# Block sums ahead of the rotations, x1 plus bias by POOL in the second phase, its forms loaded by ScalarE's queue, router's weight parts side by side

### Which function is being tuned?

```python
x = x + attn(cond(x, cond_128, ...), w_attn, w_proj, adapter_wte, gating)
# ffn on xf = conv(x):
base   = xf @ W_base.T + b_base
logits = xf @ W_router.T
rw, sel = top_k(logits, 2); rw = softmax(rw)
w    = einsum('tk,tke->te', rw, one_hot(sel, 8))
h    = einsum('td,erd->ter', xf, A)            # 8 experts of rank 16
lora = einsum('ter,te,eor->to', h, w, B) * 2
x = x + base + lora
```

### What does the change do?

The four block sums of a prepared part are made ahead of the unit's rotations, the low parts where they were. The store of the low parts goes first, and only it is waited for ahead of the next load. xn is no longer stored: the second phase reads x1 back into the buffer that also takes its result, and POOL adds the bias there, in the second phase. The second phase's forms are loaded by ScalarE's queue instead of SP's. The router's high and low weight parts lie side by side, so that one matmul of 272 columns multiplies the high activations by both; ScalarE copies the second half out and VectorE adds it to the first. The first phase's last three forms are loaded within the last attention unit.

```diff
-            def prep(k):
+            def prep_sums(k):
                 dve.wait_ge(prep_in, 32 * (k + 1))
...
                 take(T4, B21, T2, 4 * k + 3)
+            def prep_low(k):
                 for n, (s0, s1_, hi) in enumerate(...):
...
             def unit_step(g, u):
...
                     attend_softmax(n - 1)
+                if prep_at(n) is not None:
+                    prep_sums(prep_at(n))
                 rotate(K_, bK, kr, n, ((kbd_set, n),), n)
...
                 if prep_at(n) is not None:
-                    prep(prep_at(n))
+                    prep_low(prep_at(n))
...
             def store_prep(k):
-                sp.wait_ge(prep_out, 48 * (k + 1))
+                sp.wait_ge(prep_lo_out, 16 * (k + 1))
...
             def load_x(G, t):
+                p = 2 * (G % NJ) + t
                 if ffn(G):
-                    sp.wait_ge(xn_out[t], 16 * NJ)
+                    sp.wait_ge(x1_out[t], 16 * NJ)
+                    wait(sp, stored[t], 16 * (G - NJ))
+                    sp.dma_start(x1[:, t, :], x1_dram[p]).then_inc(x_in[t], 16)
+                    return
...
-            def keep(G, t):
-                sp.wait_ge(xn_set, 2 * G + t + 1)
-                sp.dma_start(xn_dram[2 * G + t], xn[:, t, :]).then_inc(xn_out[t], 16)
...
             def turn_group():
                 G = NJ - 1
                 put_aside(G - 1, 0)
                 put_aside(G - 1, 1)
-                load_form(1, 0)
-                keep(G - 1, 0)
-                load_form(1, 1)
-                keep(G - 1, 1)
-                load_form(1, 2)
-                load_form(1, 3)
                 spread(2)
-                load_form(1, 4)
                 spread(3)
-                load_form(1, 5)
                 put_aside(G, 0)
-                load_form(1, 6)
+                load_x(G + 1, 0)
                 put_aside(G, 1)
-                keep(G, 0)
-                load_x(G + 1, 0)
-                keep(G, 1)
                 load_x(G + 1, 1)

             def ffn_group(G):
                 if G > NJ:
+                    load_x(G, 0)
                     store_out(G - 1, 1)
-                if G < 2 * NJ - 1:
-                    load_x(G + 1, 1)
+                    load_x(G, 1)
                 if G < 2 * NJ - 2:
                     spread(2 * (G - NJ + 2))
                     spread(2 * (G - NJ + 2) + 1)
-                if G < 2 * NJ - 1:
-                    load_x(G + 1, 0)
                 store_out(G, 0)
...
             def add_bias(G, t):
-                if t == 0:
-                    pool.wait_ge(row1_set, 2 * G + 2)
-                else:
-                    pool.wait_ge(row2_set, G + 1)
-                wait(pool, xn_out[t], 16 * G)
+                pool.wait_ge(x_in[t], 16 * (G + 1))
+                if G > NJ and t == 0:
+                    pool.wait_ge(row1_set, 2 * G - 1)
+                if G > NJ and t == 1:
+                    pool.wait_ge(v2_set, G)
                 pool.tensor_tensor(xn[:, t, :]..., x1[:, t, :]..., bbase[:]..., ALU.add).then_inc(xn_set, 1)
...
-            for G in range(NJ):
+            for G in range(NJ, 2 * NJ):
                 for t in range(2):
                     add_bias(G, t)
...
             def hidden(G):
...
-                            for n, (a, w) in enumerate(split_passes(act_hi[f], act_lo[f], whhi, whlo)):
-                                mm = pe.matmul(bH[:, HIDDEN * t:HIDDEN * (t + 1)], a[:, c, :], w[:, KH * half + c, :],
+                            w = wh_both[:, KH * half + c, :, :]
+                            pe.matmul(bHT[:, t, 0:2 * HIDDEN], act_hi[f][:, c, :], w.rearrange("p s n -> p (s n)"),
...
+                            mm = pe.matmul(bHT[:, t, 0:HIDDEN], act_lo[f][:, c, :], w[:, 0, :],
...
+            def load_form(i):          # on ScalarE
+                act.wait_ge(prod, NPROD * (NJ - 1) + i + 1)
+                act.dma_start(wform[i][:].bitcast(F32), w_forms[1, WEIGHT_SLOT[i]]).then_inc(wform_in[i], 16)
...
                 if ffn(G):
+                    act.wait_ge(hidden_mm, j + 1)
+                    wait(act, hw_set, j)
+                    act.activation(hid[:], bHT[:, :, HIDDEN:2 * HIDDEN], ACT.Copy).then_inc(hid_lo, 1)
                     act.wait_ge(route, ROUTE_EXP + ROUTE_ALL * j)
...
             def router(G):
-                dve.wait_ge(hidden_mm, G - NJ + 1)
-                done(dve.tensor_copy(lg[:], logits))
+                dve.wait_ge(hid_lo, G - NJ + 1)
+                dve.tensor_tensor(hid[:], bHT[:, :, 0:HIDDEN], hid[:], ALU.add).then_inc(hid_set, 1)
```

More of the change, by code:

```diff
@@ L358, in mixing, with program @@
     return (Sync, clear, Tensor, Scalar, Vector), ctx_out, z_mm, z_sum, z_lo
-def program(nc, d, psum, z, zbase, y_dram, x1_dram, xn_dram, w_forms, ctx_dram, aggb_dram, weights, out):
+def program(nc, d, psum, z, zbase, y_dram, x1_dram, w_forms, ctx_dram, aggb_dram, weights, out):
     wst, whi, wlo, whi_f, w_first, w_in, w_hi, w_lo = weights
@@ L457, in program @@
         loraBhi = sb("loraBhi", [P, 3, HALF], F32R)
-        wh = sb("wh", [P, KC, HIDDEN])
-        whlo = at("whlo", wh.manual_sbuf_range[0], [P, KC, HIDDEN], F32R)
-        whhi = sb("whhi", [P, KC, HIDDEN], F32R)
+        wh = sb("wh", [P, KC, 2, HIDDEN])
+        wh_both = at("wh_both", wh.manual_sbuf_range[0], [P, KC, 2, HIDDEN], F32R)
         x8 = [x8, sb("x8_next", [P, 2 * CONV, L // PH + 1])]
         ctxb = [sb(f"ctxb{t}", [P, P]) for t in range(2)]
-        lg = sb("lg", [P, 2, NE])
+        hid = at("hid", adapters_at, [P, 2, HIDDEN])
         top = sb("top", [P, 2, 8])
@@ L480, in program @@
         prod_bank = (bA, bC, bD, bB, bA, bC, bB)
-        bConv, bH, bT = psum[:, 0:2 * 512], bank[2], bank[3]
+        bConv = psum[:, 0:2 * 512]
+        bHT = psum[:, 2 * 512:4 * 512].rearrange("p (t n) -> p t n", t=2)
+        HT = 512 - P
         consts = sem("a_consts")
@@ L533, in program @@
         prep_lo_set = sem("f_prep_lo")
-        prep_out = sem("f_prep_out")
+        prep_lo_out = sem("f_prep_lo_out")
+        prep_hi_out = sem("f_prep_hi_out")
         wform_in = [sem(f"f_wform_in{i}") for i in range(NPROD)]
@@ L558, in program @@
         x1_out = [sem(f"f_x1_out{t}") for t in range(2)]
-        xn_out = [sem(f"f_xn_out{t}") for t in range(2)]
         x8_in = [sem(f"f_x8_in{t}") for t in range(2)]
@@ L563, in program @@
         hidden_mm = sem("f_hidden_mm")
+        hid_lo = sem("f_hid_lo")
+        hid_set = sem("f_hid_set")
         route = sem("f_route")
@@ L671, in store_prep @@
             def store_prep(k):
+                gemm, c, h = prep_part(k)
                 sp.wait_ge(prep_lo_set, 3 * (k + 1))
-                gemm, c, h = prep_part(k)
-                for part, s0, s1, src in ((0, 0, 5, prep_hi), (0, 5, 7, prep_hi_two), (1, 0, 7, prep_lo)):
+                for done, part, s0, s1, src in ((prep_lo_out, 1, 0, 7, prep_lo), (prep_hi_out, 0, 0, 5, prep_hi),
+                                                (prep_hi_out, 0, 5, 7, prep_hi_two)):
                     sp.dma_start(w_forms[gemm, s0:s1, :, part, c, PREP * h:PREP * (h + 1)].rearrange("s p n -> p s n"),
-                                 src[:].bitcast(F32)).then_inc(prep_out, 16)
-                sp.wait_ge(prep_out, 48 * (k + 1))
[L679 to L682, removed]
+                                 src[:].bitcast(F32)).then_inc(done, 16)
+                sp.wait_ge(prep_lo_out, 16 * (k + 1))
+            def load_form(i):
+                sp.dma_start(wform[i][:].bitcast(F32), w_forms[0, WEIGHT_SLOT[i]]).then_inc(wform_in[i], 16)
             def load_y(G):
@@ L696, in load_x @@
                     wait(sp, v2_set, G)
-                p = 2 * (G % NJ) + t
-                rows = xn_dram[p] if ffn(G) else d["x"][2 * p:2 * p + 2].rearrange("b c l -> (b c) l")
-                sp.dma_start(x_of(G, t), rows).then_inc(x_in[t], 16)
+                sp.dma_start(xt[t][:], d["x"][2 * p:2 * p + 2].rearrange("b c l -> (b c) l")).then_inc(x_in[t], 16)
             def load_ctx(p):
@@ L708, in early @@
                     sp.wait_ge(mm_done[V_], NU * (NG - 1) + 1)
-                    load_form(0, 0)
-                    load_form(0, 1)
+                    load_form(0)
+                    load_form(1)
                 if u == 2:
                     sp.wait_ge(mm_done[V_], NU * (NG - 1) + 2)
-                    load_form(0, 2)
-                    load_form(0, 3)
+                    load_form(2)
+                    load_form(3)
                 if u == NU - 1:
                     sp.wait_ge(mm_done[V_], NU * NG - 1)
+                    sp.wait_ge(prep_hi_out, 32 * NPREP)
                     load_y(0)
@@ L728, in unit_step @@
                     early(u)
+                if n == NG * NU - 1:
+                    sp.wait_ge(mm_done[V_], NU * NG)
+                    for i in range(4, NPROD):
+                        load_form(i)
                 if not first(g, u):
@@ L734, in unit_step @@
                         sp.wait_ge(w_lo[x], g + 1)
```

(81 more changed lines are left out.)

8 lines of the change are left out of this document (1 added, 7 removed).

### What does the profiler show before the change?

How to read it: one execution, slowest core, us unless ns; L and a number is a source line. 1 busy time by engine, 2 the same in 40 slices (tenths; PEclk the granted TensorE clock), 3 DMA queues, 4 the chain that set the end, 5 groups by cost and what they waited for, 6 DMA issues and landing times.

```text
span 1244.2 us, 19823 instructions
## 1 busy us (share of the span) xinstructions
PE 1171.9 (94%) x7696; PEld 986.9 (79%) x7696; DVE 926.2 (74%) x1741; ACT 440.8 (35%) x807; POOL 59.4 (5%) x25
## 2 busy tenths in 40 slices
PE   7999999999999999999999999798999199999998
PEld 5988878878788788788788788677788188888887
DVE  5897787787797787778778788799996265665553
ACT  4443543544545444344454544222221011111110
POOL 1000000000000000000000000232332000000000
PEclk9999999999999999999999999899999599999999
DMA  7413132041041232222231587676579624334311
GB/s 235 133 51 128 26 119 94 26 153 60 28 152 64 75 101 86 72 82 86 85 112 43 186 323 283 231 217 205 186 257 346 231 89 105 107 89 107 106 39 64
DMA packets 101771, 161.09 MB, mean 129 GB/s; under 512 B 7578, under 2 KB 83886, under 8 KB 98990
## 3 DMA queue, kind: packets, MB, share of 16 engines
q1 hardware_dynamic: 101678, 159.82, 39.6%
HBM read 96.87 MB, written 62.93 MB: 128 GB/s over the span
## 4 chain that ended last, share of the span: by engine, by line
PE 81%; DVE 8%; DMA 5%; issue 3%; ACT 2%; SPq 0%; DVEq 0%; ACTq 0%
PE psum L930 41%; PE psum L999 16%; PE psum L1014 5%; PE psum L1028 3%; PE psum L913 3%; DMA f_raw<-y_scratch 2%; PE psum L260 2%; PE psum L882 2%; PE psum L898 2%; DMA xn_scratch<-f_xn 2%; PE psum L1045 2%; DVE f_x L1462 2%; PE psum L942 2%; PE psum L951 1%; PE psum L891 1%
## 5 line engine op out<-in xcount | busy, mean ns | idle before, releaser
L930 PE MATMUL psum<-z,w_hi 128*128 128x512 f32 x1536 | 483.6, 396 | 0.0
L930 PEld LDWEIGHTS psum<-z,w_hi 128*128 128x128 f32 x1536 | 284.4, 189 | 55.9
L930 PE MATMUL psum<-z,w_lo 128*128 128x512 f32 x768 | 301.3, 392 | 0.0
L999 PE MATMUL psum<-f_wform,f_act_hi 128*128 128x512 f32 x896 | 282.7, 397 | 12.3 <-DVE f_w L1448 6.8
L999 PEld LDWEIGHTS psum<-f_wform,f_act_hi 128*128 128x128 f32 x896 | 167.0, 190 | 50.2 <-issue 16.3
L999 PE MATMUL psum<-f_wform,f_act_lo 128*128 128x512 f32 x448 | 176.0, 393 | 0.0
L930 PEld LDWEIGHTS psum<-z,w_lo 128*128 128x128 f32 x768 | 145.0, 189 | 31.0
L1200 ACT ACTIVATE a_kbd<-a_kr 32x512 f32<-32x512 f32 x128 | 80.6, 630 | 234.1 <-DVE a_kr L1327 233.0
L999 PEld LDWEIGHTS psum<-f_wform,f_act_lo 128*128 128x128 f32 x448 | 85.1, 190 | 18.5
L854 POOL TENSOR_TENSOR f_xn<-f_x,_bbase 128x1024 f32<-128x1024 f32 x16 | 54.6, 3411 | 829.9 <-DVE f_x L1462 829.9
L1422 DVE TENSOR_TENSOR f_act_lo<-f_act_sum,f_act_hi 128x512 fp32r<-128x512 f32 x64 | 83.2, 1312 | 12.6 <-ACT f_act_hi L1181 12.5
(11 more groups left out here) (174 smaller groups left out, 1631.9 us busy)
## 6 DMA issues: line engine op xcount, KB each, us to landing
f_wform<-w_forms SPq DMA_DIRECT2D x14, 2048.0 KB, 14.2
w_forms<-f_prep_lo SPq DMA_DIRECT2D x16, 896.0 KB, 5.8
w_st<-in_wqkvT SPq DMA_DIRECT2D x7, 1536.0 KB, 7.0
w_forms<-f_prep_hi SPq DMA_DIRECT2D x16, 640.0 KB, 4.4
m_x<-in_x SPq DMA_DIRECT2D x16, 512.0 KB, 4.0
y_scratch<-a_ysb SPq DMA_DIRECT2D x32, 256.0 KB, 2.6
f_raw<-y_scratch SPq DMA_DIRECT2D x8, 1024.0 KB, 5.9
f_xt<-in_x SPq DMA_DIRECT2D x16, 512.0 KB, 4.8
```

The lines of the kernel that those rows point to most:

```text
L930: mm = pe.matmul(dst, w[:, c, x, :], zs, start=(c == 0 and i == 0), stop=(c == KC - 1 and i == 2))
L999: mm = pe.matmul(prod_bank[i][:], a[:, c, :], wform[i][:, w, c, :], start=(i < 4 and c == 0 and n == 0), stop=(c == KH - 1 and n == 2), sk ...
```

### How long did it take before?

| | before |
|---|---|
| time, median of 3 | 1239.93 us |
| profiled execution: its own time, and span | 1246.03 us, 1244.2 us |
| busy: PE, DVE, ACT, POOL | 1171.9, 926.2, 440.8, 59.4 us |
| POOL, x1 plus bias (L854), 16 times | 54.6 us, 3411 ns each |
| DVE, low parts of summed forms (L1422), 64 times | 83.2 us, 1312 ns each |
| DVE, low parts of plain forms (L1422), 56 times | 37.0 us, 688 ns each |
| PE busy in 960 to 1000 us, granted clock | 13.69 of 40 us, 0.66 |
| DMA share and rate in 920 to 960 us | 0.98, 332 GB/s |

### Faster or slower?

The edit saved 2.6% of the run time.

The kernel got faster: 1210.78 us, median of four runs (1210.56 to 1211.01), beside 1243.1 us for the kernel before, median of four (1238.26 to 1246.66). The ratio is 0.9743, with a 95% interval from 0.9701 to 0.9784. The profiled execution took 1210.87 us, its span is 1208.8 us; the span before was 1244.2, so the two traces differ by 35.4 us.

The account below looks back on a forecast made before the run. TensorE was taken to bound the kernel, so only its own work and the waits reaching it count. Terms: 15 + 20 + 8 + 12 - 3 = 52 us less, so 1188 us, range 1170 to 1212.

Parts of the forecast that it names:

- The router's pass: Router's pass, eight groups: 16 matmuls of 272 columns and 16 of 136 take 3.8 us, not 5.31; 12 us gained.
- POOL out of the first phase: First phase: without POOL's additions, VectorE's subtractions no longer average 1312 ns instead of 688; 8 us gained.
- The second phase: Second phase: x1's store, load and POOL's addition follow each other, about 13 of a 34 us group; 3 us lost.
- The contrary case: Second phase: x1's buffer reuse makes TensorE wait about 8 us in each of seven groups; 56 us back, 1244 us.
- The attention stage: Attention stage: block sums ahead of rotations remove TensorE's 19.2 us wait for the values; 15 us gained.
- about 4 us: Attention stage: allowance for rotations starting later by the four sums; about 4 us left for that.
- The turn: Turn between phases: x1 read back in a queue without forms; of 26.1 us standing about 6 remain, 20 us gained.

### Why the prediction came out as it did

The prediction said 1188 us, 52 us less, from four gains of 15, 20, 8 and 12 us and a loss of 3. It was 1210.8, 32.3 us less than the 1243.1 of the kernel before, and 1.2 us inside the upper end of the range of 1170 to 1212. The direction was right, and so were the prices of the router's pass and of POOL; the attention stage's loss was mis-sized, and at the turn between the phases the mechanism was wrong. No single part is the cause of the outcome: of the 35.4 us between the two traces the router's shorter pass gave 12.5, the attention stage 9.3, POOL's leaving the first phase 9.0 and the turn 6.0, with 1.4 lost at the start, which is not shown to be the change's. What is missing from the forecast is missing above all at the turn: 6.0 us where 20 were expected, since the second phase's weight forms fill the transfer engines whichever queue loads them; without these transfers the kernel took 1185.4 us. That the time still lies in the range is partly luck, as about 4.6 of the attention stage's 9.3 us have a source that the prediction did not reckon with (below). The new order of the preparation's stores and the earlier load of the first phase's last three forms were not undone by themselves, so what they give is open.

**The router's pass, forecast 12 us, gave 12.5.** Three matmuls of 136 columns became one of 272 and one of 136; the pass fell from 5.31 to 3.74 us in each of eight groups. TensorE waits for nothing in the second phase behind the turn, so every group there is 1.57 us shorter. With the old pass put back alone the kernel took 1220.3 us instead of 1210.8: each group behind the turn was 1.57 us longer again, while the turn was only 0.7 longer, in part as its waits were 0.4 us shorter; so this run shows 11.6 of the 12.5. The estimate came from the price of a neighbour's matmul of 256 columns (119 ns), which was close.

**POOL out of the first phase, forecast 8 us, gave 9.0.** The step was that POOL's additions of x1 and bias lengthen VectorE's subtractions there; the 8 us had no working, so that their size came out is partly luck. The prediction read 1312 ns as what a subtraction beside POOL takes. It is the mean of a group: in the trace before, 16 of the 64 subtractions, one for each addition, took 2.6 to 3.7 us, and the others about 0.69. Now all take 0.69. With the additions put back in the first phase, without their stores, that phase lost 8.5 of the 9.0 us and the kernel took 1222.3 us. The Trainium skill, "SBUF — State Buffer", section "SBUF: two separate sides", says that a VectorE operation with two SBUF inputs and a GpSimd operation that reads SBUF exclude each other for a whole instruction. The trace before agrees: an addition ran from 922.10 for 3.45 us, and a low part that started at 923.30 took 2.79 us instead of 0.69, ending half a microsecond behind it.

```profile
922.10 3.45 POOL L854 TENSOR_TENSOR f_xn<-f_x,_bbase 128x1024 f32<-128x1024 f32 x1 [3.16 <-DVE f_x L1462]
```

```profile
923.30 2.79 DVE L1422 TENSOR_TENSOR f_act_lo<-f_act_sum,f_act_hi 128x512 fp32r<-128x512 f32 x1 [0.76 <-ACT f_act_hi L1181]
```

**The second phase, forecast 3 us lost, lost nothing.** The step was that x1's buffer is now stored, loaded and added to in turn within a group, and that POOL slows VectorE there. POOL's blocking did move there: from the first product of the second phase's second group to the end VectorE was busy 167.9 us instead of 131.4. But it falls on the router's small operations (one of two columns took up to 2.43 us instead of 0.16), ahead of which TensorE has four products to do, and the store, load and addition fit into a group as the prediction reckoned. The contrary case, TensorE waiting about 8 us in each group, did not occur.

**The attention stage, forecast 15 us, gave 9.3.** The step was that TensorE's wait for the values, 19.2 us, goes when VectorE makes the block sums ahead of the rotations, and that about 4 us are lost because the rotations then start later. That the wait would go was right: 19.2 us became 0.8. The step that failed is the allowance of "about 4 us": it was mis-sized. With the sums moved behind the rotations, and all else kept, the stage was 14.5 us shorter still and the kernel took 1192.8 us; so their place cost 14.5 us and not 4. It cost them through ScalarE's copies, which come behind the rotated K and for which TensorE waits: those waits, 10.2 us, went with the move. In the chain that ended last VectorE's share was 8% in the kernel before, 23% in the kernel after, and 2% with the sums behind the rotations, so the four sums (1.7 us a time) stood on the path that sets the time. On the other side, a part of the 9.3 us may not be the change's at all: the trace before has three short stretches at half the clock in this stage, and the trace after has none. One of them, in the trace before, and then the same time in the trace after (the granted clock is the third number from the end):

```profile
162.00:165.00 3.00, 3.00 (x9) 2.32 (x8) 2.90 (x6) 1.40 (x4) 0.00 (x0) 0.50 1.02 322
```

```profile
162.00:165.00 3.00, 3.00 (x15) 2.49 (x14) 2.90 (x5) 0.70 (x2) 0.00 (x0) 1.00 0.97 323
```

The units with such a stretch took 25.1, 25.2 and 24.8 us where their like took 23.5, so the three are worth about 4.6 us. None of the changed kernels' profiles has one in this stage, but there is one profile of the kernel before; over the runs of that kernel made beside the experiments the mean granted clock went from 0.977 to 0.985, with spans of 1247.0 and 1235.5 us, so its time at half clock differs between executions. Whether the change removes these stretches is open.

**The turn, forecast 20 us, gave 6.0.** This is the step that failed most: of 26.1 us of standing 6 were to remain, because x1 would pass "in a queue without forms", SP's, while ScalarE's queue loads the second phase's weight forms. SP's queue has no forms, and its transfers wait for them all the same: 18.0 us of TensorE's waits were left. From 900 to 940 us the seven forms fill the transfer engines, and SP's small packets get one turn for each 16 KB packet of a form. In the kernel after:

```profile
900.00:910.00 10.00, 10.00 (x54) 8.60 (x53) 4.75 (x7) 1.12 (x2) 0.00 (x0) 1.00 0.97 375
910.00:920.00 10.00, 10.00 (x70) 9.18 (x70) 4.45 (x7) 2.23 (x4) 0.00 (x0) 1.00 0.99 390
920.00:930.00 10.00, 10.00 (x61) 8.92 (x60) 9.07 (x13) 2.62 (x5) 0.00 (x0) 1.00 1.00 373
930.00:940.00 10.00, 8.58 (x39) 6.85 (x37) 4.11 (x21) 1.46 (x5) 0.00 (x0) 1.00 1.02 366
940.00:950.00 10.00, 4.28 (x20) 4.28 (x21) 0.00 (x0) 0.00 (x0) 0.00 (x0) 0.66 0.91 190
```

The column before the last is the share of the 16 engines: full until the forms have passed. Ahead of x1's last stores SP's queue has two scatters, of eight transfers with rows of 512 bytes each, for the next convolutions. With the forms' transfers left out alone, the second scatter was issued in 3.69 us instead of 21.23, the turn was 21.2 us shorter and the kernel took 1185.4 us. Two other runs do not give that back. With the forms in rows of 4 KB instead of 16 the kernel took 1211.7 us: x1 stays behind the 2048 small packets of the scatters. With x1's stores and loads ahead of the second scatter it took 1203.3 us: they stay behind the first scatter until the forms are through. What the move of the forms to ScalarE's queue gave by itself was not measured. The Trainium skill, "DMA: Bandwidth & Descriptors", says in "Issuing engines are not separate DMA queues" that transfers from any engine's queue share the same 16 engines, and in "Queues, rings and completion order" that an engine goes round its queues packet by packet. The trace's records, one for each row, agree: 114 scatter packets against 114 form packets in five microseconds. Read beside the DMA share of 0.98 that stood in the table of before, this would have told that a second queue frees SP's order, not its transfers.

### What carries over to other kernels?

A second queue takes a large load out of the order of a first, not out of its way: where the engines' share is near 1, price the small transfers behind it by the load's end, and try to send what is needed first before the load starts (no run here did that for x1, whose rows were not ready by then). Work of an engine that looks idle on average should go where its own next user is not waiting for it; with the same four sums ahead of the rotations the kernel took 18.0 us more than with the sums behind them. A fix of the wait that ended last uncovers the next one (one wait of 26.1 us at the turn became two, of 7.1 and 10.9), so price a change by the stage's new chain.

### What did the runs show of the hardware that was not expected?

Two queues with work took turns packet for packet, not byte for byte: with 16 KB packets on the other queue 103 to 114 packets of 512 bytes started in five microseconds, with 4 KB packets 314 to 332.

A wait at the turn costs more than itself. In the kernel after, TensorE waited 7.1 us and then 10.9; the granted clock fell to half (1.2 of 2.4 GHz) within each of these waits and was 0.50 from 943.3 to 950.0 us and from 956.9 to 970.5. The convolution behind the first wait took 5.89 us and the one behind the second 6.33, where the same one a group later took 3.57. In the chain of the kernel after:

```profile
965.25 6.33 PE psum L999 x32
...
994.78 3.57 PE psum L999 x32
```

Without the forms' transfers the clock stayed whole there, and the turn got 21.2 us shorter for 16.3 us less of waiting. The other 4.9 us fit the clock: in the two stretches at half clock TensorE was busy 4.28 and 5.25 us, of which by estimate half would have been saved at the full clock.
